# Vision tower with a state-space mixer: weight scales from squares on TensorE, W1 transposed on TensorE, W2 transposed by DMA, stores by head

## The diff under test

- Scales: for each row block, TensorE multiplies each 128x128 piece with itself and adds the products in PSUM (`add_squares`); VectorE takes the diagonal with a masked sum (`weight_norms`), and the power of two comes from the root of the largest norm's exponent. `row_sum` is gone.
- W1: each raw block is transposed on TensorE into PSUM (`turn_weight`), and ScalarE and VectorE split it from PSUM straight into wa_hi and wa_lo.
- W2 is still split by ScalarE and VectorE from the raw block and transposed by DMA, now among the work of the first tile. W1 loads stand ahead of the first x loads; the order of all engines up to the first W2 product is changed.
- The first two tiles' phases and the second tile's decays are made by ScalarE instead of GpSimd.
- Stores go as four DMAs of one head each instead of one of four heads; the last half's W2 product is made in two halves of 512 columns into ps_g1, each finished and stored by itself, the last two heads from ScalarE's queue.

```diff
+SPLITS = (0, 1, 2, 3, 8, 4, 9, 5, 6, 10, 7, 11, 12, 13, 14, 15)
...
+        def attn_columns(n, part, ks):
+
+            return (wa_hi, wa_lo)[part][:, ks, n * P:(n + 1) * P]
+
+        def attn_pieces(n):
+
+            ps = (ps_g1, ps_g2, ps_g1, ps_g2, ps_a, None, ps_g2, None)[n]
+            if ps is None:
+                return [(ps_x[:, :], slice(0, 4)), (ps_p[:, :], slice(4, KB))]
+            return [(whole(ps), slice(0, KB))]
+
+        def ffn_split(n, part):
+
+            if n < KB + 2:
+                return by_token((h2_tok, x2)[n - KB][:, 1, :], part)
+            return by_token(stage[:, n - KB - 2, :], part)
+
+        def ffn_columns(n, part):
+
+            return (wf_hi, wf_lo)[part][:, :, (n - KB) * P:(n - KB + 1) * P]
+
+        def split_done(n):
+
+            return SPLITS.index(n) + 1
...
@@ @block.sync
-            def load_weights(first, end):
-                for n in range(first, end):
-
-                    src = attn_rows[n] if n < KB else ffn_rows[n - KB]
-                    sp.dma_start(raw_block(n), src).then_inc(s_wload[n], 16)
...
             def turn_weights(first, end):
                 for n in range(first, end):
 
-                    landed = s_wa[n // 4] if n < KB else s_wf
                     for part, ready in enumerate((s_whi, s_wlo)):
-                        sp.wait_ge(ready, n + 1)
-                        sp.dma_start_transpose(weight_block(n, part), split_block(n, part)).then_inc(landed, 16)
+                        sp.wait_ge(ready, split_done(n))
+                        sp.dma_start_transpose(ffn_columns(n, part), ffn_split(n, part))\
+                            .then_inc(s_wf_0 if n == KB else s_wf, 16)
...
             def store(t, i):
                 sp.wait_ge(s_result, 2 * t + i + 1)
-                sp.dma_start(out_rows[columns(t, i), :, :], result[:, i, :]).then_inc(s_out[i], 16)
-
+                for q in range(HS):
+                    sp.dma_start(out_rows[HT * t + HS * i + q, :, :], result[q * C:(q + 1) * C, i, :])\
+                        .then_inc(s_out[i], 16)
...
-            turn_weights(0, 3)
+            sp.wait_ge(s_norm, 2)
             turn_x1(0, 0)
-            turn_weights(3, KB)
-            sp.dma_start(wg_rows[0:ER, :], lora_a.rearrange("e r i -> (e r) i")).then_inc(s_wg, 16)
-            sp.dma_start(wg_rows[ER:G, :], gate_w).then_inc(s_wg, 16)
+            load_x(1)
+            turn_weights(KB, KB + 3)
+            sp.wait_ge(s_wt, KB)
+            load_lora_a(wg_rows, s_wg)
+            turn_weights(KB + 3, KB + 4)
+            turn_x1(0, 1)
+            turn_weights(KB + 4, 2 * KB)
+            turn_x2(0, 0)
             load_x(2)
...
+            t = TILES - 1
+            store(t, 0)
+            for o in range(2):
+                sp.wait_ge(s_result_last, o + 1)
+                for q in range(HS if o == 0 else 2):
+                    sp.dma_start(out_rows[HT * t + HS + q, :, o * HALF:(o + 1) * HALF],
+                                 result[q * C:(q + 1) * C, 1, o * HALF:(o + 1) * HALF]).then_inc(s_out[1], 16)
+            sp.wait_ge(s_out[0], 64 * TILES)
+            sp.wait_ge(s_out[1], 64 * (TILES - 1) + 128)
...
@@ @block.tensor
+            def add_squares(rows, ps_low, ps_high, first, last):
+
+                for k in range(KB):
+                    part = rows[:, k * P:(k + 1) * P]
+                    mm = pe.matmul((ps_low, ps_high)[k // 4][:, k % 4 * P:(k % 4 + 1) * P], part, part,
+                                   start=first and k % 4 == 0, stop=last and k % 4 == 3)
+                return mm
+
+            def square_attn(first, end):
+                for n in range(first, end):
+                    pe.wait_ge(s_wload[n], 16)
+                    mm = add_squares(raw_block(n), ps_g2[:, 0, :], ps_g2[:, 1, :], n == 0, n == KB - 1)
+                if end == KB:
+                    mm.then_inc(s_norm, 1)
+
+            def square_ffn(first, end):
+                for n in range(first, end):
+                    pe.wait_ge(s_wload[n], 16)
+                    add_squares(raw_block(n), ps_x, ps_p, n == KB, False)
+
+            def square_lora_a():
+                pe.wait_ge(s_wgn, 32)
+                add_squares(wg_norm_rows, ps_x, ps_p, False, True).then_inc(s_norm, 1)
+
+            def turn_weight(n):
+
+                for ps, ks in attn_pieces(n):
+                    for k in range(ks.start, ks.stop):
+                        mm = pe.transpose(ps[:, (k - ks.start) * P:(k - ks.start + 1) * P],
+                                          raw_block(n)[:, k * P:(k + 1) * P], ident[:, :])
+                mm.then_inc(s_wt, 1)
...
+            square_attn(0, 2)
             pe.wait_ge(s_const, 3)
-            turn_x(0)
             pe.wait_ge(s_pre_dve, EXPS + 1)
             pe.transpose(ps_p[:, 0:P], zr.rearrange("p a b -> p (a b)"), ident[:, :]).then_inc(s_pre_pe, 1)
             pe.wait_ge(s_pre_dve, EXPS + 8)
             pe.transpose(ps_a[:, 0, 0:P], zt.rearrange("p a b -> p (a b)"), ident[:, :]).then_inc(s_pre_pe, 1)
-            for first, dst, ready in ((0, ps_g1, PRE - 1), (N, ps_g2, PRE)):
+            square_attn(2, KB)
+            turn_x(0)
+            pe.wait_ge(s_pre_act, 6)
+            for first, dst, ready in ((0, ps_g1, PRE - 1), (N, ps_a, PRE)):
                 pe.wait_ge(s_pre_dve, ready)
                 for a in range(KB):
                     mm = pe.transpose(dst[:, a // 4, (a % 4) * P:(a % 4 + 1) * P], qn[:, a, first:first + 2 * N],
                                       ident[:, :])
                 mm.then_inc(s_pre_pe, 1)
+            pe.wait_ge(s_q, 1)
+            turn_weight(0)
+            pe.wait_ge(s_xt_sb, 1)
+            pe.wait_ge(s_pre_act, 3)
+            square_ffn(KB, KB + 2)
+            pe.wait_ge(s_diag, 1)
+            turn_weight(1)
+            pe.wait_ge(s_q, 2)
             s4(0, 0)
+            square_ffn(KB + 2, 2 * KB)
+            square_lora_a()
+            pe.wait_ge(s_wlo, split_done(0))
+            turn_weight(2)
+            pe.wait_ge(s_wlo, split_done(1))
+            turn_weight(3)
+            pe.wait_ge(s_xn1, 1)
+            turn_weight(4)
+            pe.wait_ge(s_diag, 2)
+            turn_weight(5)
+
+            pe.wait_ge(s_x1, 32)
+            pe.wait_ge(s_wlo, split_done(3))
+            attn_part(0, 0, range(0, 1), (0,))
+            turn_weight(6)
+            attn_part(0, 0, range(1, 5), (0,))
+            pe.wait_ge(s_wlo, split_done(4))
+            s4(0, 1)
+            attn_part(0, 0, range(5, KB), (0,))
+            pe.wait_ge(s_wlo, split_done(5))
+            turn_weight(7)
+            pe.wait_ge(s_wlo, split_done(7))
+            attn_part(0, 0, range(KB), (1,)).then_inc(s_g1, 1)
             turn_x(1)
-
-            s4(0, 1)
-            pe.wait_ge(s_q, 2)
-            pe.wait_ge(s_wa[0], 128)
-            attn(0, 0, (0,))
-            pe.wait_ge(s_wa[1], 128)
-            attn(0, 0, (1,))
             turn_lora_a()
+            attn(0, 1)
             turn_lora_b()
-
             s4(1, 0)
-            attn(0, 1)
             pe.wait_ge(s_wg_hi, 1)
             pe.wait_ge(s_wg_lo, 1)
             project(0, 0)
             pe.wait_ge(s_lb_sb, 2)
-            pe.wait_ge(s_wf, 32 * KB)
+            pe.wait_ge(s_wf_0, 32)
+            pe.wait_ge(s_wf, 32 * (KB - 1))
             ffn_part(0, 0, range(0, 6))
...
+            pe.wait_ge(s_h2, 2 * TILES)
+            for o in range(2):
+                cols = slice(o * HALF, (o + 1) * HALF)
+                for k in range(KB):
+                    if (o, k) == (0, 6):
+                        turn_lora(t, 1)
+                    for part, ws in ((0, wf_hi), (0, wf_lo), (1, wf_hi)):
+                        pe.matmul(ps_g1[:, o, :], x2_part(1, part)[:, k, :], ws[:, k, cols],
+                                  start=k == 0 and part == 0 and ws is wf_hi, stop=False)
+                pe.wait_ge(s_lora_sb, 2 * TILES)
+                pe.matmul(ps_g1[:, o, :], lora_t[:, :], lb[:, cols], start=False, stop=True).then_inc(s_g2_last, 1)
...
@@ @block.scalar
-            def row_sum(n, order):
-
-                at_least(act, s_wsum, order)
-                if n == 2 * KB:
-                    act.wait_ge(s_wg, 32)
-                    act.activation(junk[0:G, :], wg_rows, ACT.Abs, accum_out=f_sum[0:G, KB:KB + 1])\
-                        .then_inc(s_wsum, 1)
-                    return
-                act.wait_ge(s_wload[n], 16)
-                acc = w_sum[:, n:n + 1] if n < KB else f_sum[:, n - KB:n - KB + 1]
-                act.activation(junk[:, :], raw_block(n), ACT.Abs, accum_out=acc).then_inc(s_wsum, 1)
-
-            def weight_hi(first, end):
-                for n in range(first, end):
-                    act.wait_ge(s_power, 5 * (n // KB) + 5)
-                    if n >= KB:
-                        act.wait_ge(s_wlo, max(n - 1, KB))
-                    act.activation(split_block(n, 0), raw_block(n), ACT.Copy, scale=scale[:, n // KB:n // KB + 1])\
```

(225 more changed lines are left out.)

78 lines of the change are left out of this document (34 added, 44 removed).

## The computation

```python
h = K(log_dt, x, B, inv_A_real, A_imag)        # 2 * Re sum_n Cc[c,h,n] * exp(dtA[h,n] * l), (32, 128, 1024)
h = h + einsum('bsi,oi->bso', layernorm(h), attn_weight) + attn_bias
xn = layernorm(h)
base_out = einsum('bsi,oi->bso', xn, W) + b
gates = softmax(einsum('bsi,ei->bse', xn, Wr), axis=-1)
proj_r = einsum('bsi,eri->bser', xn, A)
lora_out = einsum('bser,eor->bseo', proj_r, Bm)
h = h + base_out + einsum('bse,bseo->bso', gates * 2.0, lora_out)
```

## The kernel as it stood

| | us |
|---|---|
| median of 3 runs (range) | 872.59 (872.27 to 874.11) |
| the profiled execution: time, span | 872.14, 870.3 |
| TensorE busy in the span | 787.7 (91%) |
| VectorE busy in the span | 599.4 (69%) |
| ScalarE busy in the span | 338.6 (39%) |
| VectorE busy in 0 to 30, 30 to 50, 50 to 70 us | 22.70, 15.17, 16.46 |
| VectorE busy in 70 to 80, 80 to 90, 90 to 100 us | 6.66, 9.44, 8.73 |
| TensorE busy in 0 to 30, 30 to 50, 50 to 70 us | 5.20, 4.70, 11.75 |
| TensorE busy in 400 to 450 us | 49.51 |
| granted clock in 30 to 50, 50 to 70, 80 to 90, 100 to 110, 400 to 450 us | 0.56, 0.76, 0.68, 0.54, 1.00 |

### One profiled run, no edit

How to read it: one execution, slowest core, us unless ns; L and a number is a source line. 1 busy time by engine, 2 the same in 40 slices (tenths; PEclk the granted TensorE clock), 3 DMA queues, 4 the chain that set the end, 5 groups by cost and what they waited for, 6 DMA issues and landing times.

```text
span 870.3 us, 15171 instructions
## 1 busy us (share of the span) xinstructions
PE 787.7 (91%) x5826; PEld 401.7 (46%) x5826; DVE 599.4 (69%) x1141; ACT 338.6 (39%) x561; POOL 70.1 (8%) x40
## 2 busy tenths in 40 slices
PE   0345699999999999999999999999999999999994
PEld 0323254544455454545455454545445454555442
DVE  7787857576877767676877767676877777675431
ACT  5986424242524243342524243342525242342210
POOL 0011002020201002020202001020202011000000
PEclk9778799999999999999999999999999999999998
DMA  7796923333234233333333233333333323333321
GB/s 286 195 172 121 175 50 73 69 77 72 60 72 84 51 75 73 64 77 69 63 73 81 61 68 73 64 77 67 72 73 71 72 61 72 67 63 70 67 49 48
DMA packets 189993, 72.48 MB, mean 83 GB/s; under 512 B 175348, under 2 KB 183668, under 8 KB 189976
## 3 DMA queue, kind: packets, MB, share of 16 engines
q1 hardware_dynamic: 189976, 72.27, 38.4%
HBM read 13.52 MB, written 16.78 MB: 35 GB/s over the span
## 4 chain that ended last, share of the span: by engine, by line
PE 58%; DVE 15%; issue 13%; ACT 10%; SPq 1%; DMA 1%; POOL 1%; DVEq 0%; ACTq 0%; POOLq 0%
PE ps_g L434 27%; PE ps_g L410 20%; PE ps_a L399 6%; DVE h_tok L933 2%; DVE y L919 2%; ACT junk L579 2%; ACT L566 2%; DVE h_tok L894 2%; DVE m_im L885 2%; PE ps_g L445 2%; ACT turn_u L566 2%; ACT x_tok L593 2%; DVE stat L905 1%; PE ps_x L388 1%; SPq L317 1%
## 5 line engine op out<-in xcount | busy, mean ns | idle before, releaser
L410 PE MATMUL ps_g<-wa_hi,x 128*128 128x512 f16 x1024 | 273.0, 383 | 11.3 <-DVE h_tok L933 6.0
L434 PE MATMUL ps_g<-wf_hi,x 128*128 128x512 f16 x1024 | 273.5, 380 | 8.6 <-DMA wf_lo<-stage 7.7
L410 PEld LDWEIGHTS ps_g<-wa_hi,x 128*128 128x128 f16 x1024 | 98.3, 98 | 133.6 <-issue 16.5
L410 PE MATMUL ps_g<-wa_lo,x 128*128 128x512 f16 x512 | 155.0, 382 | 0.0
L434 PE MATMUL ps_g<-wf_lo,x 128*128 128x512 f16 x512 | 153.1, 381 | 0.0
L434 PEld LDWEIGHTS ps_g<-wf_hi,x 128*128 128x128 f16 x1024 | 98.7, 99 | 117.6 <-issue 9.5
L573 ACT ACTIVATE junk<-ps_a,stat 128x1024 bf16<-128x1024 f32 x32 | 35.6, 1114 | 141.7 <-DVE stat L897 141.7
L995 DVE SCALAR_TENSOR_TENSOR result<-ps_g,unscale,h_tok 128x1024 f32<-128x1024 f32 x32 | 41.1, 1285 | 71.9 <-PE ps_g L445 71.9
L742 POOL TENSOR_TENSOR phase<-z_turn,steps_b 128x1024 f32<-128x1024 f32 x15 | 39.0, 2598 | 571.7 <-DVE turn_u L864 557.5
L399 PE MATMUL ps_a<-turn_u,m 128*32 128x128 f32 x2048 | 65.8, 283 | 19.6 <-DVE m L888 14.8
L579 ACT ACTIVATE junk<-h_tok,stat 128x1024 bf16<-128x1024 f32 x32 | 36.7, 1148 | 108.4 <-DVE stat L937 108.4
(11 more groups left out here) (157 smaller groups left out, 774.1 us busy)
## 6 DMA issues: line engine op xcount, KB each, us to landing
out<-result SPq DMA_DIRECT2D x32, 512.0 KB
x_raw<-in_x SPq DMA_DIRECT2D x64, 64.0 KB
stage<-in_L_ffn_W SPq DMA_DIRECT2D x8, 512.0 KB, 15.2
h_tok<-in_L_attn_weight SPq DMA_DIRECT2D x2, 512.0 KB, 6.1
x<-in_L_attn_weight SPq DMA_DIRECT2D x2, 512.0 KB, 8.5
result<-in_L_attn_weight SPq DMA_DIRECT2D x2, 512.0 KB, 9.9
x<-x_tok SPq DMA_TRANSPOSE x64, 3.2
x<-stage SPq DMA_TRANSPOSE x64, 3.2
```

Source lines behind the costliest of these rows:

```text
L410: mm = pe.matmul(ps_g1[:, o, :], x1_part(part)[:, k, :], ws[:, k, o * HALF:(o + 1) * HALF], start=k == 0 and part == 0 and ws is wa_hi, st ...
L434: pe.matmul(ps_g2[:, o, :], xs[:, k, :], ws[:, k, o * HALF:(o + 1) * HALF], start=k == 0 and xs is x2_hi and ws is wf_hi, stop=False)
```

## Forecast, written ahead of the run

TensorE was taken as full from about 107 us to 858 us, VectorE's work as the floor of the start. 872.6 - 14 (start) - 8 (end) = 850 us, range 841 to 862 us.

## On the chip

New time over old: 0.9889, so faster.

The changed kernel takes 863.09 us (median of 4, 862.44 to 863.63), the kernel before, run beside it, 872.43 us (871.86 to 874.11): a ratio of 0.9889, with a 95% interval of 0.9872 to 0.9907. That is 9.3 us, against 22 us forecast, and outside the range.

A forecast was written before the change was run, and what follows sets the result against it.

The forecast's parts named there:

- the end: After the last product: shorter drain, shorter last finish and no 1.30 us hold of that product, together 8 us saved.
- the start: Up to the first W2 product: begins 17 us earlier, less about 3 us of TensorE held by norms; 14 us stay.
- the shorter drain after the last finish: Kernel end: half sent early, the rest as small stores by head over two queues, about 4 us instead of 10.5 us.
- the half finish: Kernel end: the last finish, 1.28 us before, becomes 0.6 us shorter.
- the hold of the last product: Kernel end: the last product's 1.30 us hold behind the other half's finish goes.
- additional store issues stay hidden: In the loop: issuing the extra stores costs no time.
- 88 us with the waits: Start: VectorE's passes from 25 us, about 57 us, give 82 us without idle time, 88 us with waits.
- VectorE is busy nearly all the time up to that product: Start, up to the first W2 product at 106.62 us: VectorE's work is the floor of the new order.
- priced the squares: TensorE's start: 136 squares and 64 transposes at 3.68 us per 16, 46 us at worst, about 15 us in idle time.
- the next norms may hold TensorE for about 3 us: After the first W2 product: the second tile's later s4 may delay norms and cost about 3 of the 17 us.
- The rival: Start: a square costs twice a transpose's 0.23 us, adding some 31 us on TensorE, near 878 us; chance of slower 0.04.

## Review

### Why the end came near its forecast and the start gave nothing

The main cause of the measured outcome is the end of the kernel. With the new end alone (stores by head, last product in two halves) on the old start the kernel took 862.93 us, the whole change 863.09 us, the kernel before 872.3 us. With the stores by head alone it took 866.05 us. So storing by head is worth 6.2 us, the halves another 3.1 us, and the new preparation of the weights nothing that shows: from the s4 behind the first W2 product to the end of the span, the old start with the new end and the whole change both take 740.7 us, and that s4 starts no earlier with the new start (121.09 us) than with the old one (120.25 us).

- The end was forecast at 8 us and measured at 9.35 us. A store of 512 KB with 4 heads as its outermost dimension moved 55 to 86 GB/s in the middle of its run; four stores of 128 KB over 32 rows each land in 2.1 us. The steps held, but not their sizes: the shorter drain after the last finish gave 7.5 us (10.5 to 3.0 us; 6.5 forecast) and the half finish 0.53 us (0.6 forecast), and the hold of the last product was 0.91 us of idle TensorE, not the forecast 1.30 us, which is the length of the finish that it waited for.
- That the additional store issues stay hidden held: three halves of the loop, from one s4 to the third after it, take 72.88 us before and 72.87 us after.
- The start was forecast at 14 us and gave none. Two terms of its sum failed.
- First, "88 us with the waits" for the first W2 product, VectorE's work from 25 us on plus 6 us of waits: it began at 101.83 us. The work was counted well: VectorE is busy 57.2 us between 25 and 98.2 us, about where its passes for that product end, against 57 forecast. The idle time was not: 16.0 us instead of 6. The forecast rested on the reading that VectorE is busy nearly all the time up to that product, and this was wrong for the kernel before too, where it is idle 14.6 us of the same stretch. With six blocks' squares of W2 left out, 6.4 us of it vanished and the kernel took 856.4 us, 6.7 us less. The forecast priced the squares too high (0.23 us each; 0.11 us measured, 8 in 0.89 us), but took those that lie between the products for harmless. Those of the last six W2 blocks and the adapters stood 13 us long in front of the third W1 transpose and of the W2 scale, which VectorE and ScalarE needed to go on.
- Second, "the next norms may hold TensorE for about 3 us". The product that began 4.8 us earlier waited 4.84 us for the adapters' gate and 0.76 us for its copy, and the following s4 came at 121.09 us instead of 120.25 us. This is not a wait with a price of its own. When the gate was moved ahead, the next s4 came 8.9 us earlier, a wait of 5.5 us appeared at the next gate, and the kernel took 862.7 us as before the move; with the six blocks' squares left out as well it took 856.9 us, as without the move. Behind the point at which the forecast ended its count, VectorE had 16 us more to do (73.2 us busy from 25 to 120.7 us) before the steady part begins, and nothing there waits for the first W2 product.
- What the change did at the start was to exchange the limit. Before, VectorE had the gate's input ready at 110.3 us and waited 6.5 us for TensorE, whose W2 product had waited for the last W2 transposes of the DMA queue. After, those transposes are in time, but VectorE reaches the same gate 5.7 us later, through 3.3 us more idle time, with the waits for the squares and for ScalarE's high parts in it, and through 2.4 us more work; it is now the one that TensorE waits for. When VectorE's eight low parts of W2 were replaced by short fills, with all else in place, the kernel took 859.4 us, 3.7 us less, of which about 2.9 us are the fills' by the trace. So VectorE's list, together with its waits for the squares and for ScalarE, sets the start.
- The rival, squares at twice the price of a transpose, did not come: 8 squares take 0.89 us and 8 transposes beside them 0.87 us. Its 878 us comes out only without the 3 us hold; with it the forecast's own terms give 881 us (850 + 31).

Left open: how much of the 16 us idle time another order could take out without leaving out work; that was not tried.

### What to carry to other kernels

A lead at the start counts only where the engine with the longest list has it too: add up that engine's list to the first point where it waits for the others again, not to the first product that looks late. Work put on an idle engine is not free if another engine's next input stands behind it in program order; here leaving out 10.7 us of squares on TensorE took 6.7 us off the total. And look at the drain of the last store: here the DMA share was a quarter there, and storing by head was worth 6.2 us where the new start gave nothing.

### What the runs showed of the hardware that was not expected

- f32 products of 128x128 with themselves cost what f32 transposes of that size cost: 8 in 0.89 us against 8 in 0.87 us. Both were slower early: 16 transposes took 3.68 us in the kernel before, after 13.7 us without work on TensorE, and the first 32 squares of the changed kernel, from 6.83 us, took 6.50 us, a later 32, from 15.17 us, only 3.74 us. The granted clock in the profile's rows reads 1.00 in all these stretches, but for the slow ones that is hardly a reading: the clock records of these traces begin only at 29.1 us in the kernel before, behind those transposes, and at 12.4 us in the changed one, near the end of those 32 squares. In the run with the gate moved ahead the records begin at 11.5 us and the first 32 squares took 6.07 us, in the run without the squares of six W2 blocks at 9.9 us and 5.17 us: the sooner the records begin, the sooner the squares are fast. Half the clock would explain it (an `s4` of 64 products takes 3.64 us where the granted clock reads 0.50, and 1.95 us where it reads 1.00), but no record shows the clock there.
- The store of four heads and the four stores of one head are the same 128 packets of 4 KB, 0.23 and 0.25 us each on average; what differs is how many are in flight on average, 3.5 against 13.9.
- A VectorE product that takes 1.22 us elsewhere took 2.71 us at 98.62 us of the changed kernel, while GpSimd ran a 1.89 us product of its own from 98.36 us. That the two disturb each other was not tested.
